# Sixteen experts: inner blocks of 128 rows, a tile list on the partitions, and stores from the activation engine's queue

### What does this kernel compute?

```python
E, I, TOPK, SHI = 16, 176, 4, 352          # experts, inner width, experts per token, shared inner width
x2 = rmsnorm(hidden, ln2_w)                # 1024 tokens x 256
weight, chosen = top_k(softmax(x2 @ gate_w.T), TOPK)       # weights divided by their sum
for each token and each chosen expert e:
    g, u = split(x2 @ w1[e].T)             # 256 -> 2 * 176
    y += weight * ((silu(g) * u) @ w2[e].T)                # 176 -> 256
y += (silu(gs) * us) @ sh_down_w.T         # a shared expert, 256 -> 2 * 352 -> 256
```

### Which lines change?

The 48-row tails of the down weights are zero-filled to 128 rows (on GpSimd, ahead of their loads), the inner values are padded with zeros to 256, and the transposition, its copy and the down projection work on two blocks of 128. The tile list is computed with the tile's number on the partition, so that each step has 16 elements per partition or one; the number of tiles of an expert comes from rounding, their running sum from a scan. The result's store moves from SyncE's program to ScalarE's: a tile's result is copied out of PSUM two steps after its up projection, as before, and stored in the third, right behind that step's SiLU.

```diff
--- before.py
+++ after.py
@@ -3522,17 +3522,13 @@
         xgT = [T.sb(f"xgT{u}", [P, KC, P]) for u in range(2)]
         yg = [T.sb(f"yg{u}", [P, D]) for u in range(NY)]
         temps = T.sb("temps", [P, I3])
...
         gated = [T.sb(f"gated{u}", [P, I2]) for u in range(2)]
-        act_row = [T.sb(f"act_row{u}", [P, I2]) for u in range(2)]
+        act_row = [T.sb(f"act_row{u}", [P, 2 * P]) for u in range(2)]
         actT = [T.sb(f"actT{u}", [P, 2, P]) for u in range(2)]
         psG = [T.ps(f"psG{u}", [P, 512]) for u in range(3)]
         psT = [T.ps(f"psT{u}", [P, 4, P]) for u in range(2)]
@@ -3543,6 +3539,7 @@
         psXT = psX[:, 0:KC * P].rearrange("p (c t) -> p c t", c=KC)
         shared_loaded, order, made, listed = T.sem("shared_loaded"), T.sem("order"), T.sem("made"), T.sem("listed")
         w_loaded, shared_down_loaded = T.sem("w_loaded"), T.sem("shared_down_loaded")
+        tails_zeroed = T.sem("tails_zeroed")
         x_loaded = [T.sem(f"x_loaded{u}") for u in range(NB)]
         stored = [T.sem(f"stored{u}") for u in range(NY)]
         xg_turned, xgT_ready, up_ready, silu_ready, act_ready, turned, actT_ready = (
@@ -3550,7 +3547,7 @@
             T.sem("turned"), T.sem("actT_ready"))
         down_done, shared_added, yg_ready = T.sem("down_done"), T.sem("shared_added"), T.sem("yg_ready")
         UNITS = SHARED + TILES
-        MADE = 4
+        MADE = 2
         tile_at = lambda m: m - AHEAD if AHEAD <= m < AHEAD + TILES else None
         result_at = lambda m: m // 2 if m < AHEAD else min(m - AHEAD, TILES) + AHEAD // 2 + max(m - AHEAD - TILES, 0) // 2
         half_at = lambda m: m if m < AHEAD else m - TILES if m >= AHEAD + TILES else None
@@ -3564,12 +3561,12 @@
                         .then_inc(shared_loaded, 16)
                 halves = A["L2f_sdT"].rearrange("(j i) d -> i j d", j=2)
                 sp.dma_start(shd[:, :, :], halves[0:P, :, :]).then_inc(shared_down_loaded, 16)
+                sp.wait_ge(tails_zeroed, 1)
                 sp.dma_start(sht[0:TAIL, :, :], halves[P:I2, :, :]).then_inc(shared_down_loaded, 16)
-
-                rows = {}
 
                 rows_of = A["L2f_w2T"].rearrange("e i d -> i e d")
                 sp.dma_start(w2[:, :, :], rows_of[0:P, :, :]).then_inc(w_loaded, 16)
+                sp.wait_ge(tails_zeroed, 2)
                 sp.dma_start(w2t[0:TAIL, :, :], rows_of[P:I2, :, :]).then_inc(w_loaded, 16)
 
                 sp.dma_start(R.wq[:, :, :], A["L3_xattn_Wq"].rearrange("(c p) o -> p c o", p=P)).then_inc(R.wq_loaded, 16)
@@ -3577,35 +3574,23 @@
                 def load_tokens(i):
                     s = i % NB
                     wait(sp, xg_turned, i - NB + 1)
-                    rows[i] = sp.value_load(row_i[0:1, i:i + 1], min_val=0, max_val=ROWS - P)
-                    sp.dma_start(xg[s][:, :], G.rows[bass.ds(rows[i], P), :]).then_inc(x_loaded[s], 16)
-
-                def store(i):
-                    sp.wait_ge(yg_ready, i + 1)
-                    sp.dma_start(G.rows[bass.ds(rows.pop(i), P), :], yg[i % NY][:, :]).then_inc(stored[i % NY], 16)
-
-                sp.wait_ge(listed, 1)
+                    at = sp.value_load(row_i[i:i + 1, 0:1], min_val=0, max_val=ROWS - P)
+                    sp.dma_start(xg[s][:, :], G.rows[bass.ds(at, P), :]).then_inc(x_loaded[s], 16)
+
+                sp.wait_ge(listed, 2)
                 sp.wait_ge(routes.scattered, 16 * B * TOP2)
-                for i in range(NB):
+                for i in range(TILES):
                     load_tokens(i)
-                for i in range(TILES):
-                    if i + NB < TILES:
-                        load_tokens(i + NB)
-                    store(i)
 
             @block.gpsimd
             def _(pool):
+                nc.gpsimd.memset(sht[:, :, :], 0.0).then_inc(tails_zeroed, 1)
                 routes.invert(pool, G, B - 1)
+                nc.gpsimd.memset(w2t[:, :, :], 0.0).then_inc(tails_zeroed, 1)
                 pool.wait_ge(routes.rrms_ready, B)
-                nc.gpsimd.memset(ranks[:, :, :], 1.0).then_inc(made, 1)
+                nc.gpsimd.iota(number_i[:, :], pattern=[[1, 1]], base=0, channel_multiplier=1).then_inc(made, 1)
                 pool.wait_ge(made, 1)
-                nc.gpsimd.iota(numbers_i[:, :], pattern=[[1, TILES]], base=0, channel_multiplier=0).then_inc(made, 1)
-                pool.wait_ge(made, 2)
-                nc.gpsimd.affine_select(out=ranks[:, :, :], in_=ranks[:, :, :], compare_op=ALU.is_gt, fill=0.0, base=0,
-                                        pattern=[[1, E2], [-1, E2]], channel_multiplier=0).then_inc(made, 1)
-                pool.wait_ge(made, 3)
-                nc.gpsimd.tensor_copy(numbers[:, :], numbers_i[:, :]).then_inc(made, 1)
-                pool.wait_ge(made, MADE)
+                nc.gpsimd.tensor_copy(number[:, :], number_i[:, :]).then_inc(made, 1)
                 routes.scatter(pool, G, B - 2)
                 routes.add_hid(pool, G, B - 1)
                 routes.scatter(pool, G, B - 1)
@@ -3618,37 +3603,32 @@
             @block.vector
             def _(dve):
                 o = Order(dve, order)
+                for u in range(2):
+                    nc.vector.memset(act_row[u][:, I2:2 * P], 0.0)
+
                 def list_tiles():
...
-                    o.step(nc.vector.tensor_copy(row_i[one, :], at_row[one, :]))
-                    nc.vector.tensor_copy(expert_i[one, :], expert[one, :]).then_inc(listed, 1)
+                    o.step(nc.vector.tensor_scalar(tiles[:, :], psN, (P - 1) / 2, 1.0 / P, ALU.add, ALU.mult))
+                    o.step(nc.vector.tensor_scalar(tiles[:, :], tiles[:, :], ROUND, None, ALU.add))
+                    o.step(nc.vector.tensor_scalar(tiles[:, :], tiles[:, :], ROUND, None, ALU.subtract))
+                    o.step(nc.vector.tensor_tensor_scan(last_one[:, :], G.ones[:, 0:E2], tiles[:, :], 0.0,
+                                                        ALU.mult, ALU.add))
+                    o.step(nc.vector.tensor_scalar(passed[:, :], last_one[:, :], number[:, :], None, ALU.is_le))
+                    o.mark(nc.vector.tensor_reduce(expert[:, :], passed[:, :], AX.X, ALU.add))
+                    o.step(nc.vector.tensor_tensor(passed_tiles[:, :], passed[:, :], tiles[:, :], ALU.mult))
+                    o.mark(nc.vector.tensor_reduce(skipped[:, :], passed_tiles[:, :], AX.X, ALU.add))
+                    o.mark(nc.vector.tensor_scalar(at_row[:, :], expert[:, :], float(NT), None, ALU.mult))
+                    o.step(nc.vector.tensor_scalar(expert[:, :], expert[:, :], E2 - 1.0, None, ALU.min))
+                    o.step(nc.vector.tensor_tensor(skipped[:, :], number[:, :], skipped[:, :], ALU.subtract))
+                    o.step(nc.vector.scalar_tensor_tensor(out=at_row[:, :], in0=skipped[:, :], scalar=float(P),
+                                                          in1=at_row[:, :], op0=ALU.mult, op1=ALU.add))
+                    nc.vector.tensor_copy(row_i[:, :], at_row[:, :]).then_inc(listed, 1)
+                    nc.vector.tensor_copy(expert_i[:, :], expert[:, :]).then_inc(listed, 1)
 
                 def multiply(m):
                     dve.wait_ge(silu_ready, m + 1)
                     wait(dve, turned, m - 1)
-                    nc.vector.tensor_tensor(act_row[m % 2][:, :], psG[m % 3][:, I2:2 * I2], gated[m % 2][:, :], ALU.mult)\
+                    nc.vector.tensor_tensor(act_row[m % 2][:, 0:I2], psG[m % 3][:, I2:2 * I2], gated[m % 2][:, :], ALU.mult)\
                         .then_inc(act_ready, 1)
 
                 def copy_tokens(i):
@@ -3659,8 +3639,7 @@
                 def copy_act(m):
                     dve.wait_ge(turned, m + 1)
                     wait(dve, down_done, m - 1)
-                    nc.vector.tensor_copy(actT[m % 2][:, 0, :], psT[m % 2][:, 0, :])
-                    nc.vector.tensor_copy(actT[m % 2][0:TAIL, 1, :], psT[m % 2][0:TAIL, 1, :]).then_inc(actT_ready, 1)
+                    nc.vector.tensor_copy(actT[m % 2][:, :, :], psT[m % 2][:, 0:2, :]).then_inc(actT_ready, 1)
 
                 def add_shared(m):
                     b = half_at(m) // 2
@@ -3720,6 +3699,11 @@
                     wait(act, act_ready, m - 1)
                     nc.scalar.activation(gated[m % 2][:, :], psG[m % 3][:, 0:I2], ACT.Silu).then_inc(silu_ready, 1)
 
+                def store(i):
+                    act.wait_ge(yg_ready, i + 1)
+                    at = act.value_load(row_i[i:i + 1, 0:1], min_val=0, max_val=ROWS - P)
+                    act.dma_start(G.rows[bass.ds(at, P), :], yg[i % NY][:, :]).then_inc(stored[i % NY], 16)
+
                 def take(i):
                     act.wait_ge(down_done, AHEAD + i + 1)
                     wait(act, stored[i % NY], 16 * (i // NY))
@@ -3730,6 +3714,8 @@
                         silu(m)
                     if m == 1:
                         routes.exponential(act, B - 1)
+                    if m >= 3 and tile_at(m - 3) is not None:
```

(28 more changed lines are left out.)

### What does the profiler show before the change?

One profiled execution on the slowest core, in us unless ns is written; L12 is line 12 of the kernel. 1 busy time (PEld: TensorE's weight loads), 2 busy tenths in 40 slices (PEclk: granted clock), 3 DMA queues, 4 the chain that ended last, 5 costly groups with the idle time before them and its releaser, 6 DMA issues. The chain is left out here.

```text
span 1837.6 us, 29055 instructions
## 1 busy us (share of the span) xinstructions
PE 1559.2 (85%) x9134; PEld 1122.1 (61%) x9134; DVE 1332.3 (72%) x3791; ACT 821.0 (45%) x2363; POOL 638.0 (35%) x750
## 2 busy tenths in 40 slices
PE   4898899785557888888996899998978999799995
PEld 3443344463225667666774787887854555688883
DVE  6799788798977899889888257566454333478887
ACT  3133454474455766666674233332331222244552
POOL 1400021475737888787874301111120000321000
PEclk9899999798568999999998999999998999899997
DMA  4255300200939200000000600000063222522210
GB/s 160 69 148 172 133 1 1 86 1 4 177 98 358 71 1 2 1 1 1 2 1 23 197 1 29 12 13 12 28 206 100 87 89 73 192 107 92 74 48 12
DMA packets 103590, 132.48 MB, mean 72 GB/s; under 512 B 14160, under 2 KB 89136, under 8 KB 99472
## 3 DMA queue, kind: packets, MB, share of 16 engines
q1 hardware_dynamic: 94448, 112.39, 19.2%
q0 software_dynamic: 8992, 18.23, 4.0%
HBM read 85.75 MB, written 46.94 MB: 72 GB/s over the span
## 5 line engine op out<-in xcount | busy, mean ns | idle before, releaser
L2458 PE MATMUL l2fa_psQ<-l2fa_xT,l2f_home 128*128 128x128 f32 x1024 | 124.2, 281 | 6.4 <-DMA l2f_home<-in_L2f_kvT 6.4
L2458 PEld LDWEIGHTS l2fa_psQ<-l2fa_xT,l2f_home 128*128 128x128 f32 x1024 | 121.0, 197 | 8.7 <-DMA l2f_home<-in_L2f_kvT 7.0
L653 POOL TENSOR_TENSOR l0f_diag<-g_identb,l0f_mask 128x1024 bf16<-128x1024 bf16 x16 | 32.0, 2027 | 206.8 <-PE l0f_psA L948 194.9
L3247 POOL TENSOR_TENSOR route_rrms<-route_vrms,g_minus_half 128x1 f32<-128x1 f32 x8 | 5.6, 704 | 265.3 <-DVE route_vrms L3269 265.3
L2964 ACT ACTIVATE l2x_probs<-l2x_psS,l2x_nmax 128x128 f32<-128x128 f32 x256 | 90.7, 375 | 13.8 <-DVE l2x_nmax L2883 13.8
L3836 POOL DMA_INDIRECT routed_rows<-rows,route_slot_of x32 | 31.8, 993 | 181.9 <-DMA rows<-moe_yg 170.6
L2795 POOL TENSOR_TENSOR l2x_vsm<-l2x_vraw,l2x_smooth_row 128x512 f32<-128x512 f32 x64 | 91.7, 1432 | 0.0
L2786 POOL TENSOR_TENSOR l2x_probs<-l2x_probs,l2x_rtotal 128x512 f32<-128x512 f32 x64 | 66.5, 1039 | 71.0 <-DVE l2x_rtotal L2889 71.0
L3657 DVE COPY moe_xgT<-moe_psX 128x256 f32<-128x256 f32 x47 | 19.9, 424 | 91.4 <-PE moe_psX L3766 91.4
L3106 PEld LDWEIGHTS l2x_psS<-l2x_kT,l2x_qT 128*128 128x128 f32 x512 | 66.6, 193 | 23.7 <-issue 22.4
L1591 ACT ACTIVATE l2fa_probs<-l2fa_psS,l2fa_bias 128x128 f32<-128x128 f32 x128 | 45.2, 365 | 76.6 <-DVE l2fa_bias L1575 76.6
(11 more groups left out here) (545 smaller groups left out, 4702.1 us busy)
## 6 DMA issues: line engine op xcount, KB each, us to landing
rows<-g_row SPq DMA_DIRECT2D x1, 18304.0 KB, 60.3
kT_ctx<-l0f_held SPq DMA_DIRECT2D x32, 256.0 KB, 3.6
v_ctx<-l0f_held SPq DMA_DIRECT2D x32, 256.0 KB, 3.7
l3a_kT<-kT_ctx SPq DMA_DIRECT2D x8, 1024.0 KB
l3a_v<-v_ctx SPq DMA_DIRECT2D x8, 1024.0 KB
l0f_wrow<-in_L_ffn_w SPq DMA_DIRECT2D x24, 256.0 KB, 3.0
moe_xg<-rows SPq DMA_DIRECT2D x47, 128.0 KB, 2.0
rows<-moe_yg SPq DMA_DIRECT2D x47, 128.0 KB, 1.7
```

Source lines behind the costliest of these rows:

```text
L2458: last = nc.tensor.matmul(psQ[bank][:, j, :], w[:, c, h * HD:(h + 1) * HD], xT[u][:, c, :], start=(c == 0), stop=(c == KC - 1))
```

### What were the times without the change?

| | before |
|---|---|
| median of 3 runs | 1840.32 us |
| fastest, slowest | 1838.01, 1845.67 us |
| profiled execution, span (no other time of it is recorded) | 1837.6 us |
| TensorE busy, weight loads busy | 1559.2 us (85%), 1122.1 us (61%) |
| VectorE, ScalarE, GpSimd busy | 1332.3 us (72%), 821.0 us (45%), 638.0 us (35%) |
| expert stage | from about 1362 to 1572 us of the span |
| in it, 1440 to 1480 us: TensorE, VectorE, ScalarE busy | 38.72, 13.78, 9.25 us; granted clock 1.00 |

### What was predicted before the run?

The prediction took TensorE to set the expert stage's pace. It summed 14 to 19 us (tiles), plus 2 (shared halves), plus 6 (list), less 1 to 2 (store), to about 22 us: 1818 us, range 1805 to 1831.

### Did it help?

| | before | after |
|---|---|---|
| median of 20 runs | 1838.93 us | 1831.57 us |
| fastest, slowest | 1828.96, 1847.73 us | 1826.69, 1839.85 us |
| profiled execution: time, span | not recorded, 1837.6 us | 1832.25, 1830.5 us |
| TensorE, VectorE, ScalarE busy in the span | 1559.2, 1332.3, 821.0 us | 1539.7, 1326.5, 822.1 us |
| expert stage, profiled | 209.9 us | 198.5 us |

What follows compares the result with a forecast made beforehand.

Steps and rivals of the forecast that it cites:

- The step that failed: Expert stage: TensorE was taken to set the pace, so 0.30 to 0.40 us saved per tile would shorten each tile.
- The size of the row height: Down projection: 128-row blocks instead of 48-row ones were to save 0.30 to 0.40 us per tile.
- The shared halves: The 16 shared halves have the same pair of matmuls; those that TensorE binds were to give perhaps 2 us.
- the zeroing of the tail weights: Zero-filling the tail weights on GpSimd was expected to be covered, with no cost counted.
- the later store: Store issued behind the next SiLU: the gather after the tiles starts later, 1 to 2 us lost.
- The warning: Tiles: gap not from row height, store delaying each SiLU some 0.35 us, 16 us, 1853 us; slower given 0.03.
- The list: Tile list on VectorE: from 6.8 to some 2.8 us, about 4 us of TensorE idle time plus 2, together 6.
- the slow units: TensorE's units after the list's idle time run at about half clock; perhaps 2 us of them was to go.
- the first term: The 47 tiles at 0.30 to 0.40 us each were to bring 14 to 19 us.

### Why the prediction missed

The kernel became faster by about 6 us (ratio 0.9969, 0.9954 to 0.9984; medians 1838.93 and 1831.57 us) and not by the 22 us forecast, and nearly all of it came from the tile list.

**The step that failed: "in the expert stage TensorE sets the pace".** It said that a gap of TensorE taken out of a tile shortens the tile. The gap went out and the tile stayed at 3.02 us. A tile was paced by a loop through two engines: up projection, transposition of the next tile's tokens, VectorE's copy of them, and then, behind the wait for that copy, the read of the tile's expert number into a register of TensorE, 0.15 us from the copy's end to the read and 0.75 us from the read to the next up projection. The down projection runs beside the end of this loop. It had 48-row blocks, it was slow, and the slowness was slack: what it no longer takes became a longer wait for the read, 0.68 us with the releaser "issue" at the next weight load where 0.47 us stood; of 40 us of tiles TensorE was busy 38.72 before and 36.38 after. With the read moved ahead of the wait, one line, the changed kernel's tiles took 2.49 us, TensorE was busy in all of 40 us, and the kernel took 1805.49 us (ratio 0.9804, 0.9767 to 0.9842); the same line moved in the kernel before gave 2.88 us and 1833.42 us (0.9968, 0.9947 to 0.9988). That is the main cause of the miss, shown from both sides.

The trace of the kernel before told it. Two "issue" waits stood in a tile before the change, 0.33 us at the 48-row load and 0.47 us at the next unit's load. The prediction put both down to the row height and mentioned the register read only in passing, as something that might hide too. A shared half, which has the same blocks and no read, took 2.66 us; with 0.22 us for the token transposition that makes 2.88 us, so 0.14 us of a tile's 3.02 already belonged to something else, and whatever owned them had to be checked before 0.3 to 0.4 us were taken out beside it.

**The size of the row height was right.** Forecast 0.30 to 0.40 us for each pair of down blocks; measured 0.39 us in a shared half (2.66 to 2.27 us) and 0.39 us in a tile without the read in its loop (2.88 to 2.49 us). The two kernels of the second pair differ in the list and the store too, but a shared half uses neither. The second full-height weight load begins 0.22 us behind the start of the matmuls ahead of it and runs under them; the 48-row load stood 0.33 us, and so did the full-height load behind it once the read was out of the way. By the Trainium skill, "TensorE: Matmul & The Clock Gate", section "Step-by-step: what each phase is for", a weight load is pulled ahead of running matmuls when its row groups don't conflict with them or when it goes to the background weight buffer; the full-height loads in the trace agree with it, and whether the buffer was what the 48-row load missed no run here shows.

**The shared halves: forecast 2 us, measured next to nothing in the end.** Ahead of the tiles the whole change is 1.5 us shorter than the new list alone from the list's first step to the first tile (13.17 against 14.64 us), but the zeroing of the tail weights, forecast as covered, gave 1.3 us back: TensorE's first wait for the normalized tokens grew from 3.04 to 4.33 us. Behind the tiles the first gather, which waits for the last store, started 3.97 us behind the last result's copy instead of 3.21: the later store cost 0.8 us, where 1 to 2 were forecast. From that gather to the next stage passed 13.1 us instead of 13.7, so the stretch as a whole hardly moved (16.9 and 17.1 us).

**The warning: half of it came true.** The prediction named a slower outcome, 1853 us, if TensorE's gap belonged to something other than the row height and the store's issue on ScalarE held up each SiLU by 0.35 us (16 us on 1840 are 1856; which 3 us it took off it doesn't say). The gap did belong in part to something else, the read. The store's issue took 0.34 us per tile but held up no tile's SiLU: of the 63 SiLUs, 61 waited for their up projection as before, for 1.35 us within a tile, and with the read moved the tiles ran at 2.49 us with the store still on ScalarE.

**The list: forecast 6 us, measured 9.9.** The mechanism was right; the slow units were sized too small. With the new list alone TensorE idled 0.17 us instead of 4.49, about 4.3 us, and most of the rest is the clock: from the transposition behind the idle time to the third up projection after it passed 12.16 us before and 6.75 us with the new list alone, 5.4 us less for the same work, since projections took 2.71 us at the half clock and 1.45 at the full one; the granted clock of the stretch rose from 0.72 to 1.00 once the idle time was gone. Forecast were 2 us for that part. The list alone took the kernel to 1829.85 us (0.9946, 0.9923 to 0.9968).

So of the sum (14 to 19 for the tiles, 2, 6, less 1 to 2) the first term measured 0.7 us (46 periods of 140.0 us before and 139.3 after) and the list 9.9; the later store took 0.8 of its 1 to 2. The stage as a whole shrank by 11.4 us in the two profiles, the whole runs by about 6. Why not more of it shows in the whole runs stays open: in the profile after, the stage began 5.5 us later, behind code that the change doesn't touch, and whether that is chance these runs don't show.

### What carries over to other kernels?

Before a gap is priced, lay two periods of the loop side by side and name every wait of the pacing engine by its cause, the sequencer's own instructions included: TensorE was busy 97% of the time in the tiles before the change, and was still paced by a loop through VectorE; the waits showed at its weight loads (0.33 and 0.47 us in a tile), under matmul rows that covered most of them. Put register reads for dynamic addresses ahead of the waits for data they don't depend on. And an idle time of the matmul engine costs more than its length when the clock falls behind it: here 4.49 us of idle time cost 5.4 us more in the work that followed.

### What did the runs show of the hardware?

A read of one number into a TensorE register took 0.30 to 0.31 us by its own row (medians of 47), but 0.75 us from its start to the first weight load that uses it, with 0.15 us of register work and an assertion between. Run ahead of the wait, under matmuls, its row took 0.32 us as a median in the changed kernel and 0.46 in the kernel before, at most 0.56, and it cost nothing in the changed kernel: the tiles' 2.49 us are TensorE's stream, a shared half's 2.27 and 0.22 for the token transposition.

A single-input VectorE step can stand behind GpSimd. During the zeroing of the tail weights in after (POOL, 3.50 us), VectorE's step with two inputs took 0.42 us, and a reduction too, as in the kernel without the zeroing, but one small step stood until the zeroing ended (1372.49 us):

```profile
1368.99 3.50 POOL L3589 MEMSET moe_w2t<- 128x4096 f32 x1
...
1369.99 0.42 DVE L3316 TENSOR_TENSOR moe_temps<-moe_temps 128x256 f32<-128x256 f32 x1
1370.45 0.42 DVE L3320 TENSOR_REDUCE moe_temps<-moe_temps 128x16 f32<-128x256 f32 x1
1370.91 1.61 DVE L3321 TENSOR_SCALAR route_chosen<-moe_temps 128x16 bf16<-128x16 f32 x1
```

Without the zeroing, in the kernel with the new list alone, the same step took 0.17 us. The difference accounts for the 1.3 us that TensorE's first wait grew by. By the Trainium skill, "SBUF — State Buffer", section "Who interferes with whom", a tensor_scalar on VectorE in a two-port mode and a GpSimd instruction shut each other out for a whole instruction, whichever came first, while a step with two inputs meets only GpSimd's reads; this trace, where the zeroing came first, agrees with 1.61 us beside 0.42.
